# One mask matmul per batch, other places for casts and W1, and keys spread over every sixth partition, in a four-layer transformer kernel

## The chip, the cores and the metric

The kernel runs on one core of a Trainium2 chip. The metric is the device time of one execution in microseconds (us), the median of three runs.

## The reference

Four gated residual layers on x (4 batches of 256 tokens, 256 features), cut to what matters:

```
x = x + tanh(g_xattn[0]) * (fp8(layernorm(x)) @ fp8(ctx) + mask)      # per batch; fp8 = round to e4m3 by one scale per tensor, and back
x = x + tanh(g_ffn[0])   * experts(layernorm(x))                     # a router picks 2 of 8 experts per batch; then w3, b3
x = x + tanh(g_xattn[1]) * causal_attention(layernorm(x), ctx, ctx)  # 16 heads of 16 features
x = x + tanh(g_ffn[1])   * blocks(layernorm(x))                      # 4 of 16 blocks of W1, W2 per token, gelu between
```

All is kept near float32: operands of the last two layers are split into high and low parts.

## The kernel before

The program is one list of instructions for each engine (PE, ScalarE = ACT, VectorE = DVE, GpSimd = POOL, and SyncE = SP, which issues most transfers). Each list runs in order; semaphores join them. Nothing is scheduled at run time, so the order within a list is what the programmer wrote.

**First layer (about 5 to 43 us).** POOL makes inverse standard deviations (`inverse_std`, L416, memory of batch b in two instructions L420 and L421), ScalarE normalises x with them (L523) and reorders ctx into `kperm` (`key_order`, L527 to L531), VectorE takes the largest absolute values (L744 to L766), for which PE does a transpose (L1144) and a matmul (L1146) behind the first key transposes. Then per batch: ScalarE casts x and ctx, scaled, to bf16 (`two_casts`, L542 and L543), VectorE turns them into e4m3 roundings with the addition of a large constant (`round_fp8`, L781 to L792), PE transposes the rounded x (`round_transposes`, L1057 and L1068), ScalarE copies that out of PSUM (`qxT_copy`), PE multiplies (`cross`, L1088) onto the mask, VectorE adds the residual and takes statistics (`first_residual`, L797, L721 to L717). The mask is put into PSUM ahead of `cross` by `mask_rows` (L1072 to L1081): the product scale x mask row, each split into a high and a low part, as three matmuls of one row each, with the operands `scale_h`, `scale_l`, `mask_h`, `mask_l` on partition 0. VectorE's order is round_fp8(0), (1), (2), first_residual(0), round_fp8(3), first_residual(1) to (3).

In between, the keys of the third layer are made: `key_transposes`, ScalarE's `key_cast` (L533 to L536: three bf16 parts, high, middle, low) with PE's `key_minus` between them. SP sends them into `kst` by six transfers (L351), one per pair of key part and query part; each fills 16 partitions, one per feature of a head, 512 KB. After x1 is done SP loads W1 into the space of x0 (`raw_w`, L353). ScalarE's copy L637 makes its high part, POOL's `W1_rest(c)` (L445 to L448) the low part in two halves; then SP loads W2 into the same space (L357).

**Second layer (43 to 70 us).** `route`, `up`, `expert_gelu` (ACT), `down`, `mix` (L1217) and the residual. PE fills waits with `idle_turns` (L1139): matmuls whose result nobody reads.

**Third layer's queries (66 to 110 us).** Each normalised query (xn) is split into three bf16 parts held six times in `qpart`: `query_high` (ACT, L614: part 0 to 2, the high part), `query_rest` (POOL, L454: what is left), `query_middle` (parts 3 and 4; ACT L620, for batch 1 VectorE L873 and L874), `query_low` (POOL, L459: part 5). For batch 0 the same goes by halves (L646, L465, L878, L469). PE transposes 96 columns per head (16 features x 6 parts, L1244), ScalarE copies them out of PSUM (`query_copy`, L630) into `qst`. The product of `qst` and `kst` over 96 partitions is then the score in near float32. PE forms the scores once for the maxima (`row_scores`, L1278 and L1281; VectorE's L916), SP sends the maxima as three more rows into `qst` (L365), and PE forms the scores again for the exponential (`scores`, L1302; ACT L679).

The parts of a query lie as (head, part, feature): 16 features side by side per part. The transposed row 16 k + d holds part k of feature d, and the transfer for part k fills partitions 16 k to 16 k + 15 of `kst`.

**From 94 us on** slots of one batch each interleave scores, exponential, POOL's causal selection (L392), the products with the values (L1316), and the fourth layer (L1377, L694, L1384).

Of the kernel before, what the change touches and what calls it, by code (L numbers as in the profile page):

```python
# [17 lines left out]
F32 = mybir.dt.float32  # L18
# [41 lines left out]
def gated_blocks(nc, x, ctx, mask, g_xattn, g_ffn, swT, sb, w1r, b1r, w2r, b2r, w3T, b3, wrT, br, W1T, W2T, out):  # L60
# [7 lines left out]
    with ExitStack() as es:  # L68
# [3 lines left out]
        def sem(name):  # L72
            return es.enter_context(nc.semaphore(name))
# [25 lines left out]
        with ExitStack() as before_blocks:  # L99
            magic = before_blocks.enter_context(nc.sbuf_tensor("magic", [P, B, 2, C * S], BF16))  # L100
            kperm = before_blocks.enter_context(nc.sbuf_tensor("kperm", [P, T, D], F32))[:]
            with ExitStack() as before_units:
                mask_row = before_units.enter_context(nc.sbuf_tensor("mask_row", [1, B, D], F32))[:]
                mask_h, mask_l = (before_units.enter_context(nc.sbuf_tensor(n, [1, B, D], F32R))[:] for n in ("mask_h", "mask_l"))
                mask_scale = before_units.enter_context(nc.sbuf_tensor("mask_scale", [1, P], F32))[:]
                scale_h, scale_l = (before_units.enter_context(nc.sbuf_tensor(n, [1, P], F32R))[:] for n in ("scale_h", "scale_l"))
                table_first = before_units.enter_context(nc.sbuf_tensor("table_first", [P, 1], F32))
            units = before_blocks.enter_context(nc.sbuf_tensor("units", [P, 2, 4, K0, S], F32))
# [42 lines left out]
        qpart = qparts[:].rearrange("p (a t h k d) -> p a t h k d", a=2, t=TB, h=H, k=6)  # L151
# [62 lines left out]
        tanh_done, mask_scaled, mask_split, scale_split = sem("tanh_done"), sem("mask_scaled"), sem("mask_split"), sem("scale_split")  # L214
        stats = [sem(f"stats{i}") for i in range(4)]
# [114 lines left out]
        def _(sp):  # L330
# [6 lines left out]
            sp.dma_start(mask_row, mask.rearrange("b o d -> o b d")).then_inc(in_mask, 16)  # L337
# [10 lines left out]
            for part, groups in enumerate(((0, 3, 5), (1, 4), (2,))):  # L348
                sp.wait_ge((kh_done, km_done, kl_done)[part], 2)
                for k in groups:  # L350
                    sp.dma_start(kst[HD * k:HD * (k + 1), :, :], kpart[:, part, :, :]).then_inc(key_in, 16)  # L351
# [30 lines left out]
        def _(pool):  # L382
            steps = [0]

            def link(ins):
                steps[0] += 1
                ins.then_inc(pool_step, 1)
                pool.wait_ge(pool_step, steps[0])
# [34 lines left out]
            for b in range(B):  # L423
                inverse_std(0, b)

            pool.wait_ge(in_mask, 16)
            link(nc.gpsimd.tensor_copy(mask_h, mask_row))
            nc.gpsimd.tensor_tensor(mask_l, mask_row, mask_h.bitcast(F32), ALU.subtract).then_inc(mask_split, 1)
# [32 lines left out]
            W1_rest(0)  # L461
# [8 lines left out]
            W1_rest(1)  # L470
# [3 lines left out]
            query_low(1)  # L474
            pool.wait_ge(xatt_ps, B)
# [36 lines left out]
        def _(act):  # L512
# [44 lines left out]
            def qxT_copy(b):  # L557
                act.wait_ge(qxT_ps, b + 1)
                nc.scalar.copy(qxT[:, b, :, :].rearrange("p c s -> p (c s)"), PS[:, b % 2, :]).then_inc(qxT_done, 1)
# [7 lines left out]
            two_casts(1)  # L567
            qxT_copy(0)
            key_cast(1, 0)
            two_casts(2)  # L570
            qxT_copy(1)
            key_cast(1, 1)
            two_casts(3)
# [62 lines left out]
            act.wait_ge(in_W1, 16)  # L636
            nc.scalar.copy(W1_h[:].rearrange("p c n -> p (c n)"), raw_w).then_inc(W1_high, 1)  # L637
            for i in range(4, B * K0):
                expert_gelu(i)
            load_table(ACT.Exp)  # L640
            act.wait_ge(ones_in, 16)
# [58 lines left out]
        def _(dve):  # L700
# [40 lines left out]
            nc.vector.tensor_reduce(expert[:], rt_d[:, 0, :], AX.X, ALU.add)  # L741

# [25 lines left out]
            nc.vector.tensor_scalar(mask_scale, ones[0:1, :], fscale[0:1, 0:1], fscale[0:1, 1:2], ALU.mult, ALU.mult).then_inc(mask_scaled, 1)  # L768
            dve.wait_ge(mask_scaled, 1)
            link(nc.vector.tensor_copy(scale_h, mask_scale))  # L770
            nc.vector.tensor_tensor(scale_l, mask_scale, scale_h.bitcast(F32), ALU.subtract).then_inc(scale_split, 1)
# [279 lines left out]
        def _(pe):  # L1051
# [20 lines left out]
            def mask_rows(b):  # L1072

                if b == 2:
                    pe.wait_ge(kl_done, 1)
                if b == 0:
                    pe.wait_ge(scale_split, 1)
                    pe.wait_ge(mask_split, 1)
                for n, (l, r) in enumerate(((scale_h, mask_h), (scale_h, mask_l), (scale_l, mask_h))):
                    nc.tensor.matmul(PS[:, cross_bank(b), :].rearrange("p (t d) -> p t d", t=TB), l, r[:, b:b + 1, :].broadcast_to((1, TB, D)),  # L1080
                                     start=(n == 0), stop=False, skip_group_check=True)  # L1081
# [78 lines left out]
            round_transposes(3)  # L1160
            mask_rows(2)
            mask_rows(3)
            cross(2)
# [63 lines left out]
            def query_transposes(b, i):  # L1227
# [15 lines left out]
                for h in range(8):  # L1243
                    last = nc.tensor.transpose(PSB[0:KQ, query_bank(b, i), P * h:P * (h + 1)],  # L1244
                                               qpart[:, b % 2, t, 8 * half + h, :, :].rearrange("p k d -> p (k d)"), ident_b[:])
# [246 lines left out]
```

## Time and profile before

| | |
|---|---|
| median of 3 runs | 220.37 us (219.25 to 222.29) |
| the profiled execution | 221.88 us, its span 220.1 us |
| PE, DVE, ACT, POOL busy | 178.2, 139.6, 119.2, 99.2 us |

The profile page gives each engine's busy time and the chain of work that ended last, followed back from the end: at each step to what released it, or to the instruction before it on the same engine. The trace also answers with the chain in order of time, with an engine's waits and what ended them, with all instructions in order of time, and with the busy time and granted TensorE clock (PEclk, 1.00 is full speed) of any stretch. Times count from the span's start.

### The profile page before, as it was taken

The numbers are of one execution on the slowest core, as the hardware profiler recorded it, in microseconds if no ns is written. First come the engines' busy times: TensorE is split into PE (matmuls) and PEld (weight loads), VectorE is DVE, ScalarE is ACT, GpSimd is POOL, SyncE is SP. The second block draws the span as 40 slices with busy tenths as digits, with TensorE's granted clock in tenths as the row PEclk, the third lists the DMA queues.
The fourth block names the chain that finished last, engine by engine and source line by source line (L and its number), as shares of the span: only waits on it lengthen the run. The fifth ranks groups of instructions, "written<-read, shape, count | busy, mean of one in ns | idle before, by whom it ended". The sixth has DMA issues, their size and how long they took to land.

```text
span 220.1 us, 4746 instructions
## 1 busy us (share of the span) xinstructions
PE 178.2 (81%) x1773; PEld 135.9 (62%) x1773; DVE 139.6 (63%) x403; ACT 119.2 (54%) x206; POOL 99.2 (45%) x169
## 2 busy tenths in 40 slices
PE   0069749986899867789668889889996999979994
PEld 0046527663567526555455648778795787968893
DVE  4979595706569797787184985758466243755322
ACT  2696765453765966996684442573636635430220
POOL 7651011300687546495835323663447442650451
PEclk9999965699999996999996999999999699999999
DMA  6786999994000310000000000000100000000001
GB/s 197 218 346 147 112 113 112 111 133 142 4 3 1 132 63 0 5 3 2 5 0 0 3 5 3 1 0 4 31 24 0 3 24 6 20 0 27 25 0 48
DMA packets 6490, 11.42 MB, mean 52 GB/s; under 512 B 1700, under 2 KB 5188, under 8 KB 6085
## 3 DMA queue, kind: packets, MB, share of 16 engines
q1 hardware_dynamic: 5317, 10.08, 22.7%
q10 hardware_dynamic: 1088, 1.05, 1.4%
q8 instruction: 14, 0.23, 0.5%
q14 instruction: 7, 0.06, 0.1%
q0 software_dynamic: 64, 0.00, 0.1%
HBM read 6.74 MB, written 1.05 MB: 35 GB/s over the span
## 4 chain that ended last, share of the span: by engine, by line
PE 53%; DVE 20%; ACT 12%; issue 6%; POOL 4%; DMA 3%; SPq 1%; POOLq 0%; DVEq 0%; ACTq 0%
PE PS L1384 7%; PE PS L1316 5%; PE PS L1377 5%; PE PS L1302 4%; PE PS L1217 3%; DVE negm L916 3%; PE PS L1139 3%; PE PS L1080 3%; PE PS L1350 3%; DVE g_h L1008 2%; PE PS L1057 2%; PE PS L1278 2%; ACT swT_s L630 2%; ACT xn L523 2%; PE PS L1281 2%
## 5 line engine op out<-in xcount | busy, mean ns | idle before, releaser
L679 ACT ACTIVATE prob<-PS 128x384 f32<-128x384 f32 x64 | 28.1, 490 | 21.6 <-PE PS L1303 20.8
L916 DVE TENSOR_REDUCE negm<-PS 128x2 f32<-128x512 f32 (+1 forms) x48 | 31.8, 686 | 10.7 <-PE PS L1281 9.9
L506 POOL TENSOR_TENSOR g_l<-cx,g_h 128x256 fp32r<-128x256 f32 x32 | 23.5, 743 | 32.8 <-DVE g_h L1008 32.8
L392 POOL TENSOR_SCALAR_AFFINE_SELECT prob<-prob 128x256 f32<-128x256 f32 x64 | 24.9, 407 | 24.1 <-ACT prob L679 23.9
L694 ACT ACTIVATE cx<-PS 128x256 f32<-128x256 f32 x32 | 12.3, 384 | 37.2 <-PE PS L1377 26.2
L420 POOL TENSOR_TENSOR rstd<-vare,half_neg 128x2 f32<-128x2 f32 x16 | 11.1, 696 | 26.6 <-DVE vare L717 26.6
L1384 PE MATMUL PS<-W_h,g_h 128*128 128x256 f32 x64 | 20.3, 316 | 2.6 <-ACT cx L694 2.3
L1008 DVE CAST g_h<-cx 128x256 fp32r<-128x256 f32 x32 | 11.0, 350 | 14.7 <-ACT cx L694 14.4
L1278 PE MATMUL PS<-caus_b,ident_b 128*128 128x256 bf16 (+1 forms) x48 | 15.1, 314 | 4.9 <-DVE negm L916 3.8
L1384 PE MATMUL PS<-W_l,g_h 128*128 128x256 f32 x64 | 18.2, 284 | 0.0
L1384 PE MATMUL PS<-W_h,g_l 128*128 128x256 f32 x64 | 18.1, 283 | 0.0
L1377 PE MATMUL PS<-wT_h,W_h 128*128 128x256 f32 x64 | 17.9, 280 | 0.0
L1377 PE MATMUL PS<-wT_h,W_l 128*128 128x256 f32 x64 | 17.9, 280 | 0.0
L1377 PE MATMUL PS<-wT_l,W_h 128*128 128x256 f32 x64 | 17.9, 279 | 0.0
L630 ACT COPY swT_s<-PS 96x1024 bf16<-96x1024 bf16 x12 | 11.4, 1010 | 8.5 <-PE PS L1244 8.5
L1302 PE MATMUL PS<-swT_s,kst 99*128 99x256 bf16 x48 | 12.1, 282 | 4.6 <-ACT prob L679 3.8
L523 ACT ACTIVATE xn<-x,shift,rstd 128x256 f32<-128x256 f32 x20 | 10.9, 594 | 7.9 <-POOL shift L421 7.8
L1384 PEld LDWEIGHTS PS<-W_h,g_h 128*128 128x128 f32 x64 | 12.3, 192 | 4.6 <-ACT cx L694 3.0
L1316 PE MATMUL PS<-prob,vaug 128*32 128x256 f32 (+1 forms) x256 | 14.4, 344 | 0.6 <-DVE hT L937 0.6
L1057 PE MATMUL PS<-ident,kperm 128*128 128x128 f32 x16 | 4.2, 429 | 12.3 <-ACT kperm L530 12.3
L937 DVE COPY hT<-PS 128x256 f32<-128x256 f32 x16 | 6.7, 421 | 11.3 <-PE PS L1316 11.3
L1281 PE MATMUL PS<-kst,swT_s 96*128 96x128 bf16 (+1 forms) x96 | 13.7, 245 | 0.0
(205 smaller groups left out, 486.3 us busy)
## 6 DMA issues: line engine op xcount, KB each, us to landing
kst<-prob SPq DMA_DIRECT2D x6, 512.0 KB, 17.1
swT_s<-in_swT SPq DMA_DIRECT2D x1, 2048.0 KB, 7.9
x<-in_W1T SPq DMA_DIRECT2D x1, 1024.0 KB, 13.0
x<-in_W2T SPq DMA_DIRECT2D x1, 1024.0 KB, 4.9
out<-x SPq DMA_DIRECT2D x8, 128.0 KB, 1.8
x<-in_x ACTq DMA_DIRECT2D x2, 256.0 KB, 4.4
x<-in_x SPq DMA_DIRECT2D x2, 256.0 KB, 4.0
cx<-in_ctx SPq DMA_DIRECT2D x2, 256.0 KB, 6.2
```

Of the source, the lines that this page charges most:

```text
L392: return nc.gpsimd.affine_select(out=ap, in_=ap, pattern=pattern, base=base, channel_multiplier=mul, compare_op=op, fill=fill)
L506: nc.gpsimd.tensor_tensor(g_l[:, m, :], gT[:, n % 2, :], g_h[:, m, :].bitcast(F32), ALU.subtract).then_inc(g_low, 1)
L630: nc.scalar.copy(qst[b % 3][0:KQ, 8 * half:8 * half + 8, P * t:P * (t + 1)], PSB[0:KQ, query_bank(b, i), :].rearrange("k (h s) -> k h s", ...
L679: nc.scalar.activation(prob[:, u % NPROB, :], PS[:, 3 + u % 2, 0:S + P], ACT.Exp, scale=ATT_SCALE).then_inc(exp_done, 1)
L916: nc.vector.tensor_reduce(to, PS[:, n % 2, :].rearrange("p (h k) -> p h k", k=keys), AX.X, ALU.max, negate=True).then_inc(max_done, 1)
L1008: nc.vector.tensor_copy(g_h[:, n % M1, :], gT[:, n % 2, :]).then_inc(g_high, 1)
L1278: nc.tensor.matmul(v[:, :, keys - P:keys], ident_b[:], caus_b[:].unsqueeze(1).broadcast_to((P, nh, P)), start=True, stop=False, skip_group ...
L1281: last = nc.tensor.matmul(v[:, j, :], qst[b % 3][0:KQ, h0 + j, P * t:P * (t + 1)], kst[0:KQ, key_at(h0 + j), S * b:S * b + keys], start=Fa ...
L1302: nc.tensor.matmul(bank[:, 0:S], kst[0:KS, key_at(h), S * b:S * b + P], qst[b % 3][0:KS, h, :], start=True, stop=True)
L1316: last = nc.tensor.matmul(PS[32 * j:32 * (j + 1), 2, P * kt:S], vaug[:, TB * b + kt, h, :], pr, start=(kt == 0), stop=(kt == TB - 1), skip ...
L1377: last = nc.tensor.matmul(to, l[:, c, P * m:P * (m + 1)], r[:, c, :], start=False, stop=(k == 3 * C))
L1384: last = nc.tensor.matmul(PS[:, result_bank(t), 0:D], l[:, m, tok], r[:, m, :], start=(m == 0 and n == 0), stop=(m == M1 - 1 and n == 2))
```

## The change

- `mask_rows`: scale and mask now lie on 96 partitions (`scale_parts`, `mask_parts`), zero but on partitions 0, 32 and 64, where the three pairs of parts stand. One matmul over 96 rows replaces the three of one row. POOL clears the mask tile first (`mask_zero`), and the mask row is sent three times.
- ScalarE's order: two_casts(2) and two_casts(3) each come ahead of a `qxT_copy` and a `key_cast`. PE's order: mask_rows(2) and (3) come ahead of round_transposes(3).
- W1: ScalarE's high copy moves behind the last expert_gelu and the table load; POOL's W1_rest(0) moves to where W1_rest(1) was, and W1_rest(1) behind query_low(1).
- Keys and queries: the parts of a query lie as (head, feature, part). The transposed row 6 d + k holds part k of feature d, and the transfer for part k fills partitions k, k + 6, ..., k + 90. All reads and writes of one part go through the view `qpart`, now with the part index innermost; the transposes read the 96 columns through `qrows`.

```
-                mask_row = before_units.enter_context(nc.sbuf_tensor("mask_row", [1, B, D], F32))[:]
-                mask_h, mask_l = (before_units.enter_context(nc.sbuf_tensor(n, [1, B, D], F32R))[:] for n in ("mask_h", "mask_l"))
+                mask_row = before_units.enter_context(nc.sbuf_tensor("mask_row", [KQ, B, D], F32))[:]
+                mask_parts = before_units.enter_context(nc.sbuf_tensor("mask_parts", [KQ, B, D], F32R))[:]
...
-        qpart = qparts[:].rearrange("p (a t h k d) -> p a t h k d", a=2, t=TB, h=H, k=6)
+        qrows = qparts[:].rearrange("p (a t h r) -> p a t h r", a=2, t=TB, h=H)
+        qpart = qparts[:].rearrange("p (a t h d k) -> p a t h k d", a=2, t=TB, h=H, d=HD)
...
 # SP
-            sp.dma_start(mask_row, mask.rearrange("b o d -> o b d")).then_inc(in_mask, 16)
+            sp.wait_ge(mask_zero, 1)
+            for n in range(3):
+                sp.dma_start(mask_row[32 * n:32 * n + 1], mask.rearrange("b o d -> o b d")).then_inc(in_mask, 16)
...
-                    sp.dma_start(kst[HD * k:HD * (k + 1), :, :], kpart[:, part, :, :]).then_inc(key_in, 16)
+                    sp.dma_start(kst[k:KQ:6, :, :], kpart[:, part, :, :]).then_inc(key_in, 16)
...
 # POOL
                 inverse_std(0, b)
+                if b == 0:
+                    nc.gpsimd.memset(mask_row, 0.0).then_inc(mask_zero, 1)
-            pool.wait_ge(in_mask, 16)
-            link(nc.gpsimd.tensor_copy(mask_h, mask_row))
-            nc.gpsimd.tensor_tensor(mask_l, mask_row, mask_h.bitcast(F32), ALU.subtract).then_inc(mask_split, 1)
+            pool.wait_ge(in_mask, 48)
+            link(nc.gpsimd.tensor_copy(mask_parts, mask_row))
+            nc.gpsimd.tensor_tensor(mask_parts[32:33], mask_row[32:33], mask_parts[32:33].bitcast(F32), ALU.subtract).then_inc(mask_split, 1)
+            pool.wait_ge(mask_split, 1)
...
-            W1_rest(0)
             inverse_std(2, 0)
...
-            W1_rest(1)
+            W1_rest(0)
             inverse_std(2, 2)
             query_rest(1)
             inverse_std(2, 3)
             query_low(1)
+            W1_rest(1)
             pool.wait_ge(xatt_ps, B)
...
 # ScalarE
             two_casts(1)
+            two_casts(2)
             qxT_copy(0)
             key_cast(1, 0)
-            two_casts(2)
+            two_casts(3)
             qxT_copy(1)
             key_cast(1, 1)
-            two_casts(3)
             key_cast(2, 0)
...
-            act.wait_ge(in_W1, 16)
-            nc.scalar.copy(W1_h[:].rearrange("p c n -> p (c n)"), raw_w).then_inc(W1_high, 1)
             for i in range(4, B * K0):
                 expert_gelu(i)
             load_table(ACT.Exp)
+            act.wait_ge(in_W1, 16)
+            nc.scalar.copy(W1_h[:].rearrange("p c n -> p (c n)"), raw_w).then_inc(W1_high, 1)
...
 # VectorE
+            nc.vector.tensor_reduce(used_row, ident[0:KQ, 0:KQ:32], AX.X, ALU.add)
...
-            nc.vector.tensor_scalar(mask_scale, ones[0:1, :], fscale[0:1, 0:1], fscale[0:1, 1:2], ALU.mult, ALU.mult).then_inc(mask_scaled, 1)
+            nc.vector.tensor_scalar(mask_scale, used_row.broadcast_to((KQ, P)), fscale[0:KQ, 0:1], fscale[0:KQ, 1:2], ALU.mult, ALU.mult).then_inc(mask_scaled, 1)
             dve.wait_ge(mask_scaled, 1)
-            link(nc.vector.tensor_copy(scale_h, mask_scale))
-            nc.vector.tensor_tensor(scale_l, mask_scale, scale_h.bitcast(F32), ALU.subtract).then_inc(scale_split, 1)
+            link(nc.vector.tensor_copy(scale_parts, mask_scale))
+            nc.vector.tensor_tensor(scale_parts[64:65], mask_scale[64:65], scale_parts[64:65].bitcast(F32), ALU.subtract).then_inc(scale_split, 1)
...
 # PE
-                for n, (l, r) in enumerate(((scale_h, mask_h), (scale_h, mask_l), (scale_l, mask_h))):
-                    nc.tensor.matmul(PS[:, cross_bank(b), :].rearrange("p (t d) -> p t d", t=TB), l, r[:, b:b + 1, :].broadcast_to((1, TB, D)),
-                                     start=(n == 0), stop=False, skip_group_check=True)
+                nc.tensor.matmul(PS[:, cross_bank(b), :].rearrange("p (t d) -> p t d", t=TB), scale_parts,
+                                 mask_parts[:, b:b + 1, :].broadcast_to((KQ, TB, D)), start=True, stop=False, skip_group_check=True)
...
             key_minus(1, 1)
-            round_transposes(3)
             mask_rows(2)
             mask_rows(3)
+            round_transposes(3)
             cross(2)
...
-                                               qpart[:, b % 2, t, 8 * half + h, :, :].rearrange("p k d -> p (k d)"), ident_b[:])
+                                               qrows[:, b % 2, t, 8 * half + h, :], ident_b[:])
```

## Rows read from the trace of the kernel before

**Rows 1.** The page: the span, and the chain that ended last, by engine.
```profile
span 220.1 us, 4746 instructions
...
PE 53%; DVE 20%; ACT 12%; issue 6%; POOL 4%; DMA 3%; SPq 1%; POOLq 0%; DVEq 0%; ACTq 0%
```

**Rows 2.** The chain in order of time, 14 to 43 us: start, us, what.
```profile
14.55 0.36 PE PS L1144
...
18.85 2.85 PE PS L1080 x6
...
25.34 0.62 ACT magic L543
```

**Rows 3.** VectorE's waits, 15 to 46 us: total us, times, longest us.
```profile
DVE magic L781 <- ACT magic L543: 2.8, 2, 2.6
DVE x L797 <- PE PS L1088: 2.1, 1, 2.1
```

**Rows 4.** Two stretches: length, then busy us (instructions) by engine, PEclk, DMA.
```profile
39.80:42.70 2.90, 2.90 (x11) 1.62 (x9) 2.50 (x12) 1.17 (x4) 1.04 (x3) 0.51 1.03 110
42.70:50.00 7.30, 6.68 (x149) 4.96 (x148) 0.83 (x3) 3.48 (x4) 0.73 (x2) 1.00 1.02 136
```

**Rows 5.** The chain in order of time, 82 to 112 us.
```profile
82.21 1.16 POOL qparts L459
...
88.16 1.92 ACT swT_s L630 x2
...
93.98 0.28 PE PS L1302
...
106.00 1.05 ACT qparts L620
...
107.12 1.17 POOL qparts L459
```

**Rows 6.** Instructions in order of time, 85 to 88 us: start, us, engine, line.
```profile
85.06 1.15 POOL L454 TENSOR_TENSOR xn<-xn,qparts 128x512 f32<-128x512 f32 x1
...
87.22 1.03 ACT L620 CAST qparts<-xn 128x1024 bf16<-128x1024 f32 x1
```

**Rows 7.** Groups by line and shape: busy us, mean ns, idle before.
```profile
L454 POOL TENSOR_TENSOR xn<-xn,qparts 128x512 f32<-128x512 f32 x3 | 3.5, 1156 | 3.4 <-ACT qparts L614 3.4
L448 POOL TENSOR_TENSOR W_l<-x,W_h 128x1024 fp32r<-128x1024 f32 x2 | 4.7, 2364 | 0.0
L614 ACT CAST qparts<-xn 128x1536 bf16<-128x1536 f32 x3 | 4.4, 1475 | 0.0
L530 ACT COPY kperm<-cx 128x512 f32<-128x512 f32 x4 | 4.1, 1121 | 0.0
L543 ACT ACTIVATE magic<-cx,fscale 128x512 bf16<-128x512 f32 x4 | 2.9, 716 | 0.0
L412 POOL MEMSET block_of<- 128x1024 f32 x1 | 1.0, 951 | 0.0
L873 DVE CAST qparts<-xn 128x512 bf16<-128x512 f32 x1 | 0.4, 417 | 0.0
```

**Rows 8.** Instructions in order of time at 8 us; in brackets the idle time before.
```profile
8.19 2.30 ACT L523 ACTIVATE xn<-x,shift,rstd 128x256 f32<-128x256 f32 x4 [0.29 <-POOL shift L421]
```

**Rows 9.** Transfers: the issue in order of time; then issues, KB, us to landing.
```profile
19.07 13.44 SPq L351 DMA_DIRECT2D kst<-prob x6
...
kst<-prob SPq DMA_DIRECT2D x6, 512.0 KB, 17.1
x<-in_W2T SPq DMA_DIRECT2D x1, 1024.0 KB, 4.9
```

**Rows 10.** Instructions in order of time, 58 to 74 us.
```profile
58.50 1.91 ACT L637 CAST W_h<-x 128x2048 fp32r<-128x2048 f32 x1
...
66.33 0.60 ACT L644 ACTIVATE xn<-x,shift,rstd 128x256 f32<-128x256 f32 x1 [2.08 <-POOL shift L421]
...
73.88 0.42 PEld L1281 LDWEIGHTS PS<-kst,swT_s 96*128 96x128 bf16 x4
```

More of the change, by code:

```diff
@@ L102, in gated_blocks @@
             with ExitStack() as before_units:
-                mask_row = before_units.enter_context(nc.sbuf_tensor("mask_row", [1, B, D], F32))[:]
-                mask_h, mask_l = (before_units.enter_context(nc.sbuf_tensor(n, [1, B, D], F32R))[:] for n in ("mask_h", "mask_l"))
-                mask_scale = before_units.enter_context(nc.sbuf_tensor("mask_scale", [1, P], F32))[:]
-                scale_h, scale_l = (before_units.enter_context(nc.sbuf_tensor(n, [1, P], F32R))[:] for n in ("scale_h", "scale_l"))
+                mask_row = before_units.enter_context(nc.sbuf_tensor("mask_row", [KQ, B, D], F32))[:]
+                mask_parts = before_units.enter_context(nc.sbuf_tensor("mask_parts", [KQ, B, D], F32R))[:]
+                used_row = before_units.enter_context(nc.sbuf_tensor("used_row", [KQ, 1], F32))[:]
+                mask_scale = before_units.enter_context(nc.sbuf_tensor("mask_scale", [KQ, P], F32))[:]
+                scale_parts = before_units.enter_context(nc.sbuf_tensor("scale_parts", [KQ, P], F32R))[:]
                 table_first = before_units.enter_context(nc.sbuf_tensor("table_first", [P, 1], F32))
@@ L214, in gated_blocks @@
         tanh_done, mask_scaled, mask_split, scale_split = sem("tanh_done"), sem("mask_scaled"), sem("mask_split"), sem("scale_split")
+        mask_zero = sem("mask_zero")
         stats = [sem(f"stats{i}") for i in range(4)]
```

## The prediction

> **What bounds the kernel now.** I read the page first: the span, and the chain of work that ended last by engine [rows 1]. PE holds about half of that chain and no transfer holds much of it, so a faster transfer alone should buy little. Then the chain in order of time over the first 43 us, where most of the edits lie [rows 2]: two blocks of six mask matmuls (L1080), 2.85 us each (the first is shown; the second starts at 34.5), stand on it, and between them a cast of ScalarE (L543) that VectorE waits for. Then what VectorE waited for there [rows 3]: two long waits, 2.6 us for the casts of batch 2 and 2.1 us for cross(2). Outside these two VectorE runs almost without a gap from 18.2 us to the end of first_residual(3) at 42.4 us; all that comes after (POOL's inverse deviation, the last normalisation, its transposes, route) follows from that end. So VectorE bounds this stretch, and its two long waits are what there is to win. Last I read the chain of 82 to 107 us [rows 5] with what POOL and ScalarE did there [rows 6]: it goes through query_low (L459), the copies L630, query_middle (L620) and again L459, one batch's query parts after another's. Half of the edits touch these.
>
> **The change part by part.**
>
> *Masks and casts.* Eight of twelve mask matmuls go. Six of them took 2.85 us, so one takes about 0.47 us and each block of two batches shrinks from 2.85 to about 0.95. The first block therefore ends near 19.8 instead of 21.7 us [rows 2]. The second is also put ahead of round_transposes(3), into a stretch in which PE waits for VectorE, so cross(2) can follow round_transposes(3) at once: about 2.9 us sooner than now. That is more than the 2.1 us for which VectorE waited on it [rows 3]. On ScalarE, two_casts(2) now comes right after two_casts(1), ahead of a copy out of PSUM and a key cast; it would end near 21.6 us, where VectorE first asks for it near 23.5. two_casts(3) follows one copy and one key cast later, near 24.3, and is asked for near 26.1. I went on down VectorE's list with the durations of now: cross(0) to cross(3) end 0.4 us or more before VectorE wants them, even with PE at its low clock level, and the key casts pushed back are wanted only by PE steps with slack. So both waits go and no new one takes their place: 2.6 + 2.1 = 4.7 us, of which I count 4.6, as small gaps stay.
>
> *What the 96-row mask costs.* Operations on 96 partitions take as long as on one: the columns stay 1024 and 128. New is POOL's memset of 1024 columns, after the first inverse deviation. Its price is that of the other 1024-column memset, 0.95 us (L412) [rows 7]. It sits where POOL is in time by about half of that, and ScalarE's next normalisation waits for POOL there [rows 8], so that and all of ScalarE's queue behind it (key_order(1) too) moves back by about 0.45. The key transposes wait for key_order(1), and the transpose for the largest values (L1144) stands right behind them on PE, at 14.55 us [rows 2]: the scales, and so VectorE's whole stretch, come 0.4 us later. The two further mask transfers and the wait in SP's queue put the loads behind them back by under 1 us; they are wanted much later, and the masks' split is done before the scales are. Net of the early part: 4.6 - 0.4 = 4.2 us gained.
>
> *W1 later.* The copy L637 (1.91 us) moves behind the last gelu and the table load. ScalarE now waits 2.08 us for POOL right after that [rows 10], and the copy only changes places with work ahead of that wait: 0. W1_rest(0) leaves a place where POOL waits anyway and takes the slot of W1_rest(1): 0. But W1_rest(1), 2.36 us (L448) [rows 7], now stands between query_low(1) and query_rest(2). query_rest(2) (L454) now ends at 86.21; ScalarE's query_middle(2) (L620), which waits for it, starts at 87.22 [rows 6]. The cover is thus 1.0 us and 1.35 us are left, on the chain: behind L620 on ScalarE stand two query copies (L630), for which the maxima's transposes and the first scores wait [rows 5]. The W2 transfer, which waits for W1_rest(1) in SP's queue, is issued about 12 us later than now, lands 4.9 us on [rows 9], and is there just before ScalarE asks for it. Loss: 1.35 us.
>
> *Key transfers.* The six are issued from 19.07 us on, and with a median of 17.1 us they all have landed by about 52 [rows 9]. Their first reader starts at 73.88 [rows 10]. Whatever a wider spread over partitions gives is hidden: 0. It also frees W1's transfer, whose reader has moved back too: 0.
>
> *Query parts with the part index innermost.* This pays for the new key order. Every write into and every read out of the parts by ScalarE, VectorE and POOL now steps 12 bytes from element to element, where now 16 elements lie side by side; the transposes read the same 96 in a row. No row has that step. The lower bound is nothing. For the upper I take the one row with strided writes: key_order (L530) writes 4-byte elements 32 bytes apart and takes 1.121 us, where the contiguous cast of as many elements (L543) takes 0.716: 0.405 us more for 512 elements [rows 7]. A gain I exclude: no access becomes shorter or fewer. On the chain stand, for POOL, L459 of batch 1, L454 of batches 2 and 3 and L459 of batch 3, 512 elements each: 4 x 0.405 = 1.6. For ScalarE, L620 twice (1024: 0.8 each) and L614 of batch 3 (1536: 1.2): 2.8. For VectorE, L873 and L874 [rows 7], 0.4 each: 0.8. Together 5.2 at the upper bound. I choose the upper bound for POOL and nothing for the other two: 12 bytes lie nearer to L543's 2 than to L530's 32, but POOL, at 1.156 us for 512 elements where VectorE's cast of 512 takes 0.417, shows that moving its elements is what it spends its time on. The first batch's parts are made while PE still mixes; without that cover up to 0.4 more. Cost: 1.6 us.
>
> The Trainium skill, GPSIMD Engine Reference, section "Performance pitfalls for Q7 kernels", says that a POOL read of SBUF with a step of over 8 bytes costs about half as much again. By it the four would cost 0.58 each and the sum would be 0.7 us worse; no row here shows it. The skill's SBUF — State Buffer, section "Door 1: The DMA port swizzle", puts the limit for free strides at lines of 16 bytes, which speaks for nothing on ScalarE and VectorE; L530, at 32 bytes, agrees as far as it goes.
>
> *Sum.* -4.2 + 1.35 + 0 + 1.6 = -1.2 us against the profiled execution, which took 221.88 us (its span is 220.1; 1.8 lie around it). That execution is 1.5 above the median of the three runs, 220.37, which I take as the base: 219.2 us.
>
> **The rivals.**
>
> 1. Strides cost nothing anywhere. Only the early gain and the wait behind W1_rest(1) are left: -2.85, 217.5 us. If W1_rest(1) hides as well, because ScalarE comes late there for another reason: -4.2, 216.2 us.
>
> 2. The other side: strides cost on every engine what L530 paid: -4.2 + 1.35 + 5.2 = +2.35, 222.7 us, slower than before. It decides from 2.85 of these 5.2 us on, just over half of L530's extra. For it speaks that L614 and L620 are pure element movers; against it the smaller step.
>
> 3. PE's clock. The granted clock is at the low level, 0.51, until 42.7 us and at the high one through route [rows 4]; it rose behind cross(3), in the first idle turns. Every matmul ahead of that point moves, so the rise can come later against route than now. PE's 6.7 busy us of that window at half the clock would cost, as idle turns stand among them, about half as much again: 3.3 us, so 222.5. It can also keep the high level from 24 us on; VectorE then hides the gain.
>
> 4. The stepped transfers are slower. From 1.6 times their present time on they would reach the first reader; at twice, 14 us are lost, over 230. For it speaks no row; nor does a row show a transfer with such a step.
>
> **How the numbers follow.** Forecast (POOL alone pays) 0.45; strides free 0.24, with W1_rest(1) hidden too 0.09; strides at full price 0.09; late clock 0.10; slower transfers 0.03. The predicted time is that of the first, 219.2 (its own range 218 to 220.6). The three runs of before spread from 219.25 to 222.29, so about 2%, 4.4 us, is what a measurement can tell from no change. 80% of the cases lie from 215.6 (free, hidden, and 0.6 of spread) to 223.2 (full price with the same). Faster by over 2% (below 216.0) are half of the hidden case and the lower tail of the free one, with some for an early gain larger than I count: 0.13. Slower by over 2% (above 224.8): slow transfers, and full price or late clock together with something else, 0.10. The rest, 0.77, is within 2%.
>
> **What would show it.** Early part right: VectorE has no wait over 0.5 us for L543 or L1088, and first_residual(3) ends near 38.2. W1: POOL's second L448 between L459 and L476, and ScalarE idle before L620 for POOL's L454. Strides: L454 and L459 near 1.56 us, L620 near 1.04, L614 near 1.47, L873 near 0.42. Transfers: a shorter landing and no reader that moves with it. The forecast is wrong if L620 or L614 lengthen by half, if PE is at its low level in route, or if the first scores start more than 4 or less than 1 us sooner than at 93.98 us [rows 5].

## The result, and the profile after

| | before | after |
|---|---|---|
| median | 220.5 us (219.25 to 222.29) | 237.41 us (236.28 to 238.13) |
| span of the profiled execution | 220.1 us | 235.2 us |

The changed kernel is slower: ratio 1.0755, 95% interval 1.0669 to 1.0842. Forecast were 219.2 us and 215.6 to 223.2, with a chance of 0.10 for slower by over 2%. Here and below, ratios leave out executions more than 1.5% above the fastest of their kernel and medians hold all, so the two can differ where one kernel scatters more.

The page of the kernel after: its span, and the chain that ended last, by engine. Against [rows 1] PE's share of the chain falls by ten points; ScalarE, POOL and "issue" gain.

```profile
span 235.2 us, 4733 instructions
...
PE 43%; DVE 20%; ACT 15%; POOL 10%; issue 8%; DMA 2%; POOLq 0%; DVEq 0%; SPq 0%; ACTq 0%
```

VectorE's waits between 15 and 46 us after (total, times, longest), to set beside [rows 3]. The two long ones are gone; the 5.2 us are VectorE's idle time until route ends, behind all of its work of this stretch.

```profile
DVE hT L824 <- PE PS L1122: 5.2, 1, 5.2
DVE xn L735 <- POOL shift L426: 1.1, 1, 1.1
DVE amaxr L770 <- PE PS L1152: 0.7, 1, 0.7
...
```

Groups by line and shape after, 60 to 130 us (busy us, mean ns, idle before). L622, L628, L462, L467 and L882 are the L614, L620, L454, L459 and L873 of before [rows 6, 7].

```profile
L622 ACT CAST qparts<-xn 128x1536 bf16<-128x1536 f32 x3 | 16.0, 5322 | 0.0
L628 ACT CAST qparts<-xn 128x1024 bf16<-128x1024 f32 x2 | 7.2, 3590 | 1.1 <-POOL xn L462 1.1
...
L467 POOL TENSOR_TENSOR qparts<-xn,qparts 128x512 bf16<-128x512 f32 x3 | 5.7, 1911 | 6.8 <-ACT qparts L628 6.8
...
L462 POOL TENSOR_TENSOR xn<-xn,qparts 128x512 f32<-128x512 f32 x3 | 4.2, 1391 | 6.7 <-ACT qparts L622 6.7
...
L882 DVE CAST qparts<-xn 128x512 bf16<-128x512 f32 x1 | 1.0, 1026 | 1.1 <-POOL xn L462 1.1
```

ScalarE's three-part cast took 1475 ns and takes 5322; its two-part cast went from about 1.03 us to 3.59. POOL waits 6.7 and 6.8 us in all for them. In the chain in order of time after, 66 to 128 us, these casts stand as steps of their own (beside [rows 5]):

```profile
73.42 5.23 ACT qparts L622
78.72 1.39 POOL xn L462
...
84.20 2.06 POOL W_l L456
86.27 1.75 POOL vaug L484
88.02 1.35 POOL xn L462
...
117.33 3.60 ACT qparts L628
121.00 1.91 POOL qparts L467
122.95 1.94 PE PS L1252 x16
```

W1_rest(1) (84.20) stands between query_low(1) and query_rest(2), as predicted. The first scores come at 100.3 us (93.98 before), the last query_low at 121.0 (107.12 before). Issues of transfers after, to set beside [rows 9]: KB, median us to landing.

```profile
kst<-prob SPq DMA_DIRECT2D x6, 512.0 KB, 10.1
```

### The profile page after: what moved, and what is told of

It reads as the page before. It is cut to its first block, busy times and chain, and to the rows that moved or that the text cites. A ratio compares the mean times of both kernels' runs of the same rounds, so it can differ in the third digit from the quotient of the medians.

```text
span 235.2 us, 4733 instructions
## 1 busy us (share of the span) xinstructions
PE 177.0 (75%) x1764; PEld 136.9 (58%) x1765; DVE 144.8 (62%) x404; ACT 138.9 (59%) x206; POOL 105.0 (45%) x170
## 4 chain that ended last, share of the span: by engine, by line
PE 43%; DVE 20%; ACT 15%; POOL 10%; issue 8%; DMA 2%; POOLq 0%; DVEq 0%; SPq 0%; ACTq 0%
PE PS L1392 7%; PE PS L1385 5%; PE PS L1324 5%; PE PS L1310 4%; PE PS L1252 3%; ACT xn L531 3%; POOL rstd L425 3%; PE PS L1289 3%; ACT qparts L622 2%; PE PS L1358 2%; PE PS L1286 2%; ACT swT_s L638 2%; DMA x<-in_x 2%; DVE g_h L1017 2%; DVE xb L955 2%
## 5 line engine op out<-in xcount | busy, mean ns | idle before, releaser
L425 POOL TENSOR_TENSOR rstd<-vare,half_neg 128x2 f32<-128x2 f32 x16 | 12.9, 806 | 25.2 <-DVE vare L725 24.9
L1252 PE MATMUL PS<-ident_b,qparts 128*96 128x128 bf16 x128 | 13.7, 285 | 10.2 <-POOL qparts L467 8.3
L1286 PE MATMUL PS<-caus_b,ident_b 128*128 128x256 bf16 (+1 forms) x48 | 17.1, 356 | 5.4 <-DVE negm L925 4.4
L1017 DVE CAST g_h<-cx 128x256 fp32r<-128x256 f32 x32 | 10.9, 350 | 14.7 <-ACT cx L702 14.4
L1252 PEld LDWEIGHTS PS<-ident_b,qparts 128*96 128x96 bf16 x128 | 12.7, 176 | 11.9 <-POOL qparts L467 8.9
L1289 PE MATMUL PS<-kst,swT_s 96*128 96x128 bf16 (+1 forms) x96 | 16.1, 278 | 0.0
L622 ACT CAST qparts<-xn 128x1536 bf16<-128x1536 f32 x3 | 16.0, 5322 | 0.0
## 6 DMA issues: line engine op xcount, KB each, us to landing
kst<-prob SPq DMA_DIRECT2D x6, 512.0 KB, 10.1
```

The source lines that it names most:

```text
L622: nc.scalar.copy(qpart[:, b % 2].rearrange("p t h k d -> p (t h) k d")[:, :, 0:3, :], q.broadcast_to((P, TB * H, 3, HD))).then_inc(qh_done, 1)
L1286: nc.tensor.matmul(v[:, :, keys - P:keys], ident_b[:], caus_b[:].unsqueeze(1).broadcast_to((P, nh, P)), start=True, stop=False, skip_group ...
L1289: last = nc.tensor.matmul(v[:, j, :], qst[b % 3][0:KQ, h0 + j, P * t:P * (t + 1)], kst[0:KQ, key_at(h0 + j), S * b:S * b + keys], start=Fa ...
```

## The experiments

Each kernel was timed beside the kernel before, whose medians lay between 220.1 and 220.9 us; a ratio is that to the kernel before of the same batch of runs. In code, dots stand for lines left out.

### Layout and key transfers put back, and these two alone

`e1_old_layout`, in the changed kernel; `e2_layout_alone` is the kernel before with the reverse edit:

```
-        qpart = qparts[:].rearrange("p (a t h d k) -> p a t h k d", a=2, t=TB, h=H, d=HD)
+        qpart = qparts[:].rearrange("p (a t h k d) -> p a t h k d", a=2, t=TB, h=H, k=6)
...
-                    sp.dma_start(kst[k:KQ:6, :, :], kpart[:, part, :, :]).then_inc(key_in, 16)
+                    sp.dma_start(kst[HD * k:HD * (k + 1), :, :], kpart[:, part, :, :]).then_inc(key_in, 16)
```

> The changed kernel with only the layout of the query parts and the six key transfers put back as they were (16 features side by side per part, 16 partitions in a row per transfer). Theory, strided writes: the 12-byte step is the whole loss. Then the early gain (4.2 us by my sum) less W1_rest(1)'s 1.35 us shows undisturbed: about 2.85 us below the kernel before, near 217.6 us, L622 back at 1.47 us and L628 at 1.04. Rival, order of casts, masks and W1: if the moves themselves lose time in the third layer, it stays above 225 us. Rival, late PE clock: if the low granted clock of 80 to 100 us is a cause and not a consequence, that stretch keeps 0.50 here and the time lies above 222.

> The kernel before with only the layout of the query parts (part index innermost) and the key transfers to every sixth partition. Theory, strided writes: the loss of the change without its gains, 16.9 us (237.4 less 220.5) plus 2.85 = 19.7 us, so near 240 us, ScalarE's three-part cast at 5.3 us. Rival, casts, masks and W1 carry the loss: within 3 us of the kernel before, below 224.

`e2` took 238.61 us, ratio 1.0829 (1.0761 to 1.0897): the loss is in these two edits; the order of casts, masks and W1 is not its cause. But `e1` did not come out at 217.6. Its casts are back (L621 1474 ns, L627 1040), yet its four times were 221.8, 225.8, 229.8 and 231.2 us. The chain of its profiled execution, the fastest of the four, from 41.48 us on:

```profile
41.48 2.61 PE PS L1121 x95
44.09 3.64 issue
47.74 0.87 PE PS L1121 x21
```

In the middle of route, one unbroken run of matmuls, PE stands 3.64 us for nothing that the profile shows ("issue"). first_residual(3) began 4.6 us sooner than before (35.8 for 40.4), but the first `up` began at 54.6 us, as before: the early gain is eaten here. None of the three theories had such a gap.

### What holds PE up in route

`e4_spread_keys_old_layout` is `e1` with the transfer to every sixth partition kept; `e5_spread_keys_alone` is the kernel before with that alone:

```
-                    sp.dma_start(kst[HD * k:HD * (k + 1), :, :], kpart[:, part, :, :]).then_inc(key_in, 16)
+                    sp.dma_start(kst[k:KQ:6, :, :], kpart[:, part, :, :]).then_inc(key_in, 16)
```

> The changed kernel with the old layout of the query parts, and with the key transfers to every sixth partition kept. Rows of keys and queries then don't pair, so the scores are sums of the wrong products; the work in time is the same. Against e1_old_layout only the key transfers differ. In e1's trace PE stood 3.64 us for nothing the profile shows in route (L1121, from 44.09 us), while its transfers filled the DMA engines (1.04 until 45 us); in the changed kernel they ended earlier and route had no such gap. Theory, the crowded DMA engines hold up PE there: no gap over 1 us in route, time near 217.6 us (220.5 - 2.85), its executions within 2 us of each other. Rival, key transfers are hidden as predicted and e1's loss is the clock's: the gap or its scatter stays, 221 to 231 us.

> The kernel before with only the key transfers to every sixth partition (rows of keys and queries don't pair, the scores are sums of the wrong products, the work in time is the same). Theory that these transfers cost only what PE waits in route: before shows one such gap of 0.62 us there, so 220.5 - 0.6, which is no measurable difference. Rival, wider transfers help more than PE's gap, for example by W1 landing sooner for ScalarE: over 2 us faster.

`e4` took 217.50 us (216.7 to 220.0; ratio 0.9892, 0.9820 to 0.9963): 217.6 was expected, within 2 us. Route runs through from 41.62 us without a gap, `up` begins at 49.5. `e5` took 218.25 us (0.9871, 0.9825 to 0.9917), 2.5 us less than before, where I had expected 0.6 and no measurable difference: a miss. `up` begins 0.6 us sooner than in the trace of before, the first scores 0.9; the rest comes later, where I have no single cause.

`e1_again` is `e1` once more, for a longer execution:

> e1_old_layout once more, for the trace of an execution of the longer kind (its four took 221.8 to 231.2 us). Theory, the gap in route varies: an execution of 226 us or more shows a gap of 8 us and more there. Rival, the clock: the gap stays near 3.6 us and up or mix run at half the granted clock.

Its two executions took 226.72 and 229.78 us, ratio 1.0378 (1.0281 to 1.0475). The chain of the first reads:

```profile
42.18 2.53 PE PS L1121 x91
44.71 6.24 issue
50.95 0.88 PE PS L1121 x17
```

The gap has grown to 6.24 us (8 were expected), and behind it the granted clock is 0.50 from 50 to 55 us, where it is 0.57 in `e1_old_layout` and 1.00 in `e4`: both theories hold a part. What arrives in the gap? Transfer queues of `e1_old_layout` (packets, MB, share of 16 engines) from 44.0 to 44.5 us, the only half microsecond between 36 and 51 us with an instruction packet:

```profile
q1 hardware_dynamic: 16, 0.06, 100.3%
q8 instruction: 1, 0.02, 21.6%
```

and of `e4` from 37.5 to 38.0 us:

```profile
q1 hardware_dynamic: 15, 0.08, 75.0%
q8 instruction: 1, 0.02, 17.2%
```

In each of the two traces this is the first packet of queue q8 within the span, and it comes 6.5 us later where the key transfers fill all engines. In `e1_again` it comes at 47.5, and PE resumes at 50.95, between 3.0 and 3.5 us behind it; in `e1_old_layout` 3.2 to 3.7 lie between the two (44.0, 47.74). The kernel before has the same at a smaller size, in its chain:

```profile
46.14 2.21 PE PS L1114 x84
48.35 0.62 issue
48.97 0.91 PE PS L1114 x20
```

Its packet comes at 45.5 us, where `e5` has it at 36.0 and no gap.

The Trainium skill, Runtime: NRT & Kernel Launch, section "Instruction fetch mechanics", says that an engine's program is refilled in blocks of 16 KiB over a DMA queue of its own, and that the cost is mostly hidden. The packet's size agrees (14 packets of q8 move 0.23 MB in each run). If the gap is that refill, "mostly hidden" holds in `e4` and not in `e1`, where PE stood 3.64 us.

`e8_three_keys_later` is `e1` with half of the key transfers moved behind route, in the old pattern:

```
-            for part, groups in enumerate(((0, 3, 5), (1, 4), (2,))):
+            for part in range(3):
...
             sp.dma_start(raw_w, W1T.rearrange("p c n -> p (c n)")).then_inc(in_W1, 16)
+            sp.wait_ge(route_ps, 1)
+            for part, k in ((0, 3), (0, 5), (1, 4)):
+                sp.dma_start(kst[HD * k:HD * (k + 1), :, :], kpart[:, part, :, :]).then_inc(key_in, 16)
```

> e1_old_layout with three of its six key transfers issued only after route, behind W1's transfer; partitions 16 in a row as before, nothing left out. Theory, what the key transfers leave of the DMA engines decides how late PE's instructions come: only half as many bytes stand ahead of route, so no gap over 1 us in L1121, up starting near 49.5 us and the time near 217.5, as with e4. Rival, it is the pattern of 16 partitions in a row itself and not the load: the gap of 3.6 to 6.2 us stays, and the time with it, 222 to 230 us.

224.94 us, ratio 1.0259 (1.0177 to 1.0341), not 217.5; yet route has no gap and `up` begins at 49.4, as the theory said. Its chain later:

```profile
57.28 0.98 PE PS L1217 x19
58.26 3.80 issue
62.06 1.10 PE PS L1217 x13
```

The gap went with the transfers: issued behind route, they take 0.87 to 1.02 of the engines from 45 to 55 us and 0.80 from 55 to 60, and now PE stands in `down`. The packet of q8 comes at 58.5 here (53.0 in `e4`), again 3.1 to 3.6 us ahead of PE's next matmul. With `e4` this shows that key transfers in the old pattern cause the gap. That a block of instructions is what PE waits for is read from the order of the packets, not shown by an edit.

### What a write at a step costs

`e3_probe_steps`:

> A kernel of its own that computes nothing of the reference and only copies 512 elements per partition, on ScalarE, then VectorE, then GpSimd, into bf16 with a step of 2, 4, 6, 8, 12 and 16 bytes, into 4-byte elements with a step of 4, 8, 12 and 32 bytes, into runs of three bf16 every 12 bytes, and from bf16 with a step of 2 and 12 bytes. Theory A, a narrow write that does not fill its word pays: ScalarE's 12-byte bf16 copy takes about 1.9 us (3.4 ns an element, as in the change), 4-byte elements at 12 bytes stay near 0.7 to 1.1, reads are free, and all bf16 steps from 4 bytes on cost the same. Theory B, the distance in bytes pays: 4-byte elements at 12 bytes cost what bf16 ones do, and 16 bytes cost more than 4. Runs of three: by A each run pays once or twice (1536 elements in 2 to 4 us), by B like single ones (about 5.3).

Some of the groups by line and shape of this kernel: 512 elements per partition (1536 in runs of three). The tile's name gives the step in bytes; narrow tiles hold bf16, wide ones 4-byte elements. narrow_two and wide_four are contiguous.

```profile
L46 ACT CAST narrow_two<-src 128x512 bf16<-128x512 f32 x2 | 1.2, 618 | 1.6 <-DMA src<-in_x 1.5
L46 ACT CAST narrow_four<-src 128x512 bf16<-128x512 f32 x2 | 1.5, 760 | 0.1
L46 ACT CAST narrow_twelve<-src 128x512 bf16<-128x512 f32 x2 | 3.8, 1893 | 0.1
L46 ACT CAST narrow_sixteen<-src 128x512 bf16<-128x512 f32 x2 | 4.9, 2454 | 0.1
L46 ACT CAST runs_of_three<-src 128x1536 bf16<-128x1536 f32 x2 | 3.8, 1890 | 0.1
L46 ACT COPY wide_four<-src 128x512 f32<-128x512 f32 x2 | 1.2, 617 | 0.1
L46 ACT COPY wide_twelve<-src 128x512 f32<-128x512 f32 x2 | 1.7, 868 | 0.1
L46 ACT COPY wide_thirtytwo<-src 128x512 f32<-128x512 f32 x2 | 2.2, 1106 | 0.1
L46 ACT CAST from_narrow<-narrow_twelve 128x512 f32<-128x512 bf16 x2 | 1.7, 870 | 0.1
L46 DVE CAST narrow_two<-src 128x512 bf16<-128x512 f32 x2 | 0.9, 427 | 33.8 <-ACT from_narrow L46 33.8
L46 DVE CAST narrow_twelve<-src 128x512 bf16<-128x512 f32 x2 | 2.0, 1017 | 0.1
L80 POOL TENSOR_TENSOR narrow_twelve<-src,narrow_two 128x512 bf16<-128x512 f32 x2 | 3.8, 1896 | 0.2
```

Both theories are half right. A narrow write pays far more than a wide one at the same 12 bytes: 1.28 us over the contiguous copy on ScalarE against 0.25. But it also grows with distance, from 4 to 16 bytes by (2454 - 760) / 12 = 141 ns per byte of step for 512 elements. And three elements side by side cost as much as one (1890, 1893): on this engine the price is that of the stretch passed over, whatever stands in it. 4-byte elements at 32 bytes pay 0.49 us, near the 0.405 that the prediction read off L530 [rows 7]: that number was about right, for another kind of write.

`e6_parts_innermost` takes this back into the changed kernel:

```
-                q = heads(tiles(xn, b)).unsqueeze(2)
-                nc.scalar.copy(qpart[:, b % 2].rearrange("p t h k d -> p (t h) k d")[:, :, 0:3, :],
-                               q.broadcast_to((P, TB * H, 3, HD))).then_inc(qh_done, 1)
+                q = heads(tiles(xn, b)).unsqueeze(3)
+                nc.scalar.copy(qpart[:, b % 2].rearrange("p t h k d -> p (t h) d k")[:, :, :, 0:3],
+                               q.broadcast_to((P, TB * H, HD, 3))).then_inc(qh_done, 1)
...
```

> The changed kernel, layout and transfers as they are, with only the order inside ScalarE's many-part casts turned: for each feature the three (two) parts side by side, then the next feature, instead of 16 features 12 bytes apart per part. Every instruction writes the same bytes to the same places. Theory, the price is the stretch that a pass covers, whatever stands in it: e3_probe_steps took 1.89 us for 512 runs of three and as much for 512 single elements, so L622 falls from 5.32 to about 1.9, L628 from 3.59 to about 1.9, and with two of each on the chain the time falls by about 2 x 3.4 + 2 x 1.7 = 10.2 us, to about 227. Rival, each element stepped into a 12-byte line pays: L622 stays at 5.3 and the time at 237.

227.94 us, ratio 1.0365 (1.0234 to 1.0496), 9.5 less than the change for the same bytes in the same places in another order. Groups of ScalarE, 60 to 130 us:

```profile
L622 ACT CAST qparts<-xn 128x1536 bf16<-128x1536 f32 x3 | 5.7, 1909 | 0.0
...
L628 ACT CAST qparts<-xn 128x1024 bf16<-128x1024 f32 x2 | 3.8, 1904 | 1.1 <-POOL xn L462 1.1
```

### A layout without holes, and W1 as before

`g1_grouped_parts` orders the 96 rows by groups, so that every write fills its stretch and the key transfers still spread:

```
+        q_high = qrows[..., 0:3 * HD].rearrange("p a t h (d k) -> p a t h d k", k=3)
+        q_mid = qrows[..., 3 * HD:5 * HD].rearrange("p a t h (d k) -> p a t h d k", k=2)
+        q_low = qrows[..., 5 * HD:6 * HD]
...
+        def key_rows(k):
+            return slice(k, 3 * HD, 3) if k < 3 else slice(3 * HD + k - 3, 5 * HD, 2) if k < 5 else slice(5 * HD, 6 * HD)
...
+                    sp.dma_start(kst[key_rows(k), :, :], kpart[:, part, :, :]).then_inc(key_in, 16)
```

`g2_grouped_W1_before` undoes W1's moves in it, `g2_five_rounds` repeats that:

```
+            act.wait_ge(in_W1, 16)
+            nc.scalar.copy(W1_h[:].rearrange("p c n -> p (c n)"), raw_w).then_inc(W1_high, 1)
             for i in range(4, B * K0):
...
+            W1_rest(0)
             inverse_std(2, 0)
...
-            W1_rest(0)
+            W1_rest(1)
             inverse_std(2, 2)
...
-            W1_rest(1)
```

> The changed kernel with another order of the 96 rows: 48 rows feature by feature with the three high parts side by side, then 32 with the two middle parts, then 16 with the low part; key transfers step 3, 2 and 1 partitions. All 96 rows of a head are then written in runs without holes on ScalarE (three-part and two-part casts) and GpSimd, and only GpSimd's reads step 6 and 4 bytes. Theory, holes between narrow writes are the price: L622 near 1.5 to 1.9 us and L628 near 1.0 to 1.3, the early gain stays, 217 to 219 us. Rival, the step is free and reading order or anything else in the layout costs: over 225 us. If the narrower spread of the transfers (8 and 4 ways where every sixth partition gave more) brings the gap in route back: 219 to 223 us with scatter.

> g1_grouped_parts with ScalarE's W1 copy and both W1_rest at their places of before. Theory: W1_rest(1) between query_low(1) and query_rest(2) costs 1.35 us by the prediction, so 1.35 us less than g1, near 216 to 217 us, faster than the kernel before. Rival, W1_rest(1) is hidden in g1: no difference.

> g2_grouped_W1_before in five rounds against the kernel before. Expected 216.3 us, ratio 0.980 with an interval that stays under 0.99.

`g1` took 218.44 us (ratio 0.9890, 0.9841 to 0.9938); its casts take 1475 and 1040 ns, as before the change; transfers land after 13.3 us (median) and route has no gap. `g2` took 216.32 us (its four times were 216.19, 216.29, 216.34 and 224.17) and in `g2_five_rounds` 216.19, ratio 0.9824 (0.9776 to 0.9873): faster than both kernels, by 1.8% against the kernel before. ScalarE's wait for POOL ahead of query_middle, 1.2 us in `g1`, is gone.

### What the masks and casts bring

`h_none` puts both back in `g2`, `h_masks` the casts, `h_casts` the masks (their diffs are those of the change, reversed). `before_again_a` and `_b` are the kernel before, two more traces.

> g2_grouped_W1_before with masks (three matmuls of one row, their places on PE) and casts of before: the kernel before with only the grouped parts and their transfers. Theory: like e5_spread_keys_alone, 218.3 us, the last first_residual starting near 40.4 us; GpSimd's reads at a step add 0.2.

> g2_grouped_W1_before with only the casts of before: the 96-row masks alone. Theory, two independent waits as the prediction summed them: VectorE's wait for the casts of batch 2 (2.6 us) stays, the one for cross(2) goes; the last first_residual starts near 40.4 - 2.1 + 0.4 = 38.7 us, the time is 2.6 us above g2, near 219. Rival, the two stand on one chain and the first hides the second: no gain over h_none at that start (40.4 to 40.8 us).

> g2_grouped_W1_before with only the masks of before: the casts sooner alone. Theory, two independent waits: the one for the casts goes (2.6 us), that for cross(2) (2.1) stays, the last first_residual starts near 37.8 us, the time 1.7 us above g2, near 218. Rival: casts alone only move the wait to PE's mask matmuls, so that the wait for cross grows to over 4 us and the start stays near 40.4.

216.83, 216.62 and 216.25 us, each from four times, all within a microsecond of `g2`; no order can be told among them. The last first_residual began at 37.4, 36.8 and 35.5 us. Neither theory for the halves is decided by the times. By the starts the casts alone would do all (35.9 with both), but the mask matmuls of `h_casts` ran at a higher pace than those of the kernel before, so this is not shown. In `h_none`'s trace the last four mask matmuls of the first block follow each other in 0.23 us, as in `h_casts`; in the trace of before they took 0.43. VectorE waits 1.1 and 0.6 us in `h_none`.

> The kernel before, unchanged, another profiled execution. In its first trace VectorE waited 2.6 us for the casts and 2.1 for cross(2), and the six mask matmuls took 0.43 us each, the pace of 1.2 GHz; in h_none, whose masks and casts are the same, the last four took 0.23 each, and the waits were 1.1 and 0.6. Theory, PE's pace in that execution made the waits: here they lie anywhere between, and go with the pace of the mask matmuls (0.23 each: waits 1.7 in all, last first_residual near 37.4 us; 0.43 each: 4.7 and 40.4). Rival, the transfers of h_none made them shorter: here 0.43 each and 4.7 again.

> As before_again_a, one more execution of the kernel before, with the same two expectations.

Both show 0.43 us and waits of 2.6 to 2.7 and 1.8 us again: the trace of before was no exception. So `h_none` was timed anew:

> h_none again, in five rounds, against g2_five_rounds (216.19 us) for what the new masks and casts bring when layout and transfers are in order. By h_none's first runs: 0.6 us, 216.8. By the prediction: 4.2 us, 220.4. Trace: TensorE at the lower pace in the first mask matmuls (0.43 us each) makes VectorE's two waits 4.5 us, the last first_residual starts near 40.4; at the higher pace (0.23) 1.7 and 37.4.

218.95 us in twelve times, ratio 1.0002 (0.9955 to 1.0049). VectorE's longest wait for the casts and its wait for cross there, with the mask matmuls of the first block at 0.43 us:

```profile
DVE magic L784 <- ACT magic L546: 2.9, 2, 2.7
...
DVE x L800 <- PE PS L1090: 0.5, 1, 0.5
```

Against `g2_five_rounds` the early edits are worth 2.8 us by the medians, (1.0002 - 0.9824) x 220.5 = 3.9 by the ratios. One wait is of full length and the other short, the last first_residual at 38.8: a third form that the expectation did not list. It fits the pace block by block: here the second block of mask matmuls began at 0.24 us each (0.43 in the three traces of before), and in all five traces the long wait stands behind a block at 0.43 and the short one behind a faster one. `h_none`'s two traces have the same transfers and differ in the first wait, 1.1 for 2.7, so the transfers do not make that difference. What decides the pace stays open: the granted clock is shown as 1.00 from 18 to 22 us both in `h_none` and in the trace of before.

## Why the prediction was wrong

Terms as the experiments give them, by difference of medians and of ratios (times 220.5 us):

| step | forecast | medians | ratios | from |
|---|---|---|---|---|
| masks and casts | -4.2 | -2.8 | -3.9 | `h_none_five_rounds`, `g2_five_rounds` |
| W1 later | +1.35 | +2.2 | +1.5 | `g2_five_rounds`, `g1` |
| key transfers | 0 | -2.5 | -2.8 | before, `e5` |
| query parts | +1.6 | +19.9 | +19.0 | `e4`, after |

They were taken in different surroundings and need not add up; against the measured +16.9 the medians give +16.8, which is in part luck, as the ratios give +13.8.

**The step that failed: "I choose the upper bound for POOL and nothing for the other two".** The mechanism was named, strides on pure element movers, and it was mis-sized twelvefold, past the upper bound of 5.2 us. The bound came from L530, which writes 4-byte elements; "12 bytes lie nearer to L543's 2 than to L530's 32" set the distance of one kind of write against another kind. Per instruction, L622 rose by 3.85 us and L628 by 2.55 where I had 0 (1.2 and 0.8 at the bound); L467 by 0.76 and L462 by 0.23 where I had 0.4; L882 by 0.61 where I had 0. The sign that the prediction gave for this, L620 or L614 longer by half, came for both. From batch 1's query_rest to the last query_low stand, in this order, L462, L467, L462, L628, L467, L622 and L628: 2 x 0.23 + 2 x 0.76 + 2 x 2.55 + 3.85 = 10.9 us. The starts of the traces:

| start, us | before | e1 | e4 | after | g2 |
|---|---|---|---|---|---|
| last first_residual | 40.4 | 35.8 | 35.9 | 35.9 | 35.9 |
| first up | 54.6 | 54.6 | 49.5 | 49.8 | 49.4 |
| first query_rest, batch 1 | 78.0 | 78.0 | 72.9 | 78.7 | 72.8 |
| last query_low | 107.1 | 109.4 | 104.2 | 121.0 | 101.7 |
| last scores | 183.1 | 182.5 | 177.3 | 198.2 | 176.8 |

From `e4` to after: 5.8 us at query_rest, 16.8 at query_low (11.0 between), 20.9 at the last scores. That 10.9 meets 11.0 so closely is luck: in the traces the time from batch 1's query_rest to its query_low is 3.6 us after and 4.2 in `e4`, so not every lengthening stands on the path, and others stand in its place. Of these the granted clock is one that shows: from 80 to 100 us it is 0.59 after and 0.75 in `e4`, from 100 to 140 us 0.86 and 1.00. What it costs by itself no run separates from the casts.

The path was too short as well. The prediction had batch 1's three-part cast off the chain and up to 0.4 us for the first batch's parts. But 5.8 us are lost before batch 1's query_rest: the halves of batch 0 take 1060 ns for 405 (L654) and 2099 for 614 (L657), so that ScalarE's first query copy starts 2.0 us later (68.7 for 66.7), and behind it L622 takes its 3.85 more.

The Trainium skill's rule in SBUF — State Buffer, section "Door 1: The DMA port swizzle", by which one can step up to eight bf16 for free, did not hold here: at a step of six (12 bytes) ScalarE's cast took 1893 ns for 618. The Trainium skill's figure in GPSIMD Engine Reference, section "Performance pitfalls for Q7 kernels", about half as much again for a read at over 8 bytes, was high for L462, which rose by a fifth (1156 to 1391 ns).

**Masks and casts.** Both waits went, and no new one came, as predicted; first_residual(3) began 4.5 us sooner. The time gained is smaller than that, 2.8 by the medians and 3.9 by the ratios, and in `e1`, with the key transfers in the old pattern, it was lost again in route.

**W1 later.** Right in place; the wait of 1.1 us (after) to 1.6 (`e1`) lies around the 1.35; its price in time was 1.5 to 2.2 us.

**"Whatever a wider spread over partitions gives is hidden: 0."** Missed. I looked for the readers of their data and found none before 73.88 us; what they delay is PE in route, and by the order of the packets its instructions, another user of the same engines. The 0.62 us of "issue" within route stood in the chain of before, and I did not ask what it was. Why `e5` gains 2.5 us and not these 0.62 stays open.

**Rivals.** The second, strides cost on every engine, named the right cause and side at a quarter of its size (5.2 us for 19.9). The late clock did not come: route runs at a granted clock of 1.00 after (40 to 45 us). Transfers at that step were not slower but faster, 10.1 us for 17.1 [rows 9].

## What to carry to other kernels

Before an operand is laid out for the sake of a transfer, price every engine that writes it, with the same width and step: a bf16 written every 12 bytes cost three times a contiguous one on ScalarE. If several copies go side by side, make them the innermost dimension of one write, or group the rows so that each write fills its stretch. And a transfer whose data nobody waits for can still cost time, here 2.5 us; in these traces it came with a late block of instructions on the same transfer engines. So look up a gap marked "issue" in an unbroken run of matmuls in the transfer queues before you call a big transfer hidden.

## What was not expected of the hardware

- On ScalarE three bf16 side by side every 12 bytes cost what a single one does (1890 and 1893 ns for 512 places), and VectorE pays for the same step too (1017 for 427).
- PE stood for 3.64, 6.24 and 3.80 us for nothing that the profile shows, each time behind key transfers that filled the engines, and resumed 3.0 to 3.7 us after a packet of instructions.
- One order of mask matmuls ran at 0.43 us each in six traces that begin alike and at 0.23 in two others; what the engine did before was the same, the granted clock was shown as 1.00, and no run here tells what decides it.
